# Moving one group of row maxima, splitting the wait at the head of a loop, and using both column halves for the recurrence of a spectral layer

### What does this kernel compute?

```python
# attention, t: (8, 1024, 64)
q = rope(einsum('bse,fe->bsf', ln(t), w_q)); k = rope(einsum('bse,fe->bsf', ln(t), w_k))
att = where(causal, einsum('bqhd,bkhd->bhqk', q, k) / sqrt(64), -inf)
att = softmax(att, axis=-1)                    # needs a maximum of each row
t = t + einsum('bsf,ef->bse', einsum('bhqk,bkhd->bqhd', att, v), w_o)
# spectral layer, u = ln(t); four scales see the first T, T/2, T/4, T/8 tokens
def _stu(u, sigma, phi, Mu, Mpp, Mpm):
    return _compute_spectral(u, sigma, phi, Mpp, Mpm) + _compute_ar_u(Mu, u)
def _compute_ar_u(Mu, u):                      # the recurrence: 3 taps back in time
    out = zeros(...)
    for i in range(3):
        ui = pad(u, ((0, 0), (i, 0), (0, 0)))[:, :sl]
        out = out + einsum('btd,de->bte', ui, Mu[i])
    return out
t = t + sum(stacked * weights)                 # the raw tokens t are added as well
```

### What was edited?

In heads 1 and 3 of a turn "max g" goes from behind step 3's scores to the place before "dR" of step 2. The list becomes S2, j, g, dR, S3, out, row where it was S2, j, dR, S3, g, out, row; "out" so follows three places behind "g", and "row" three behind "dR". At the loop's head the first unit waited for all reads of the turn before; now it waits for all but the last of each engine, and the second unit for the last ones. In the spectral stage the weights of the recurrence are 64 columns wide and no longer 128 with zeros; even tokens (p = 0) go to the lower half of the accumulator and odd ones (p = 1) to the upper half, in turn. The raw tokens alternate the halves by image, and for the three short segments one product covers both parities, so that a group has 24 such products where it had 32.

```diff
     1: [[("max", "i")],
         [("max", "e"), ("max", "k"), ("dT",)],
-        [("max", "j"), ("dR",)],
-        [("max", "g"), ("out",), ("row",)],
+        [("max", "j"), ("max", "g"), ("dR",)],
+        [("out",), ("row",)],
...
-                            elif n == 0:
-                                pe.wait_ge(s_act, it * ACT_BODY + ACT_AHEAD)
-                                pe.wait_ge(s_dve, it * DVE_BODY + DVE_AHEAD)
+                            elif n < 2:
+                                pe.wait_ge(s_act, it * ACT_BODY + (ACT_AHEAD - 1 + n))
+                                pe.wait_ge(s_dve, it * DVE_BODY + (DVE_AHEAD - 1 + n))
...
-        mixu = sb("mixu", [P, 2, NSC, 3, P])
+        mixu = sb("mixu", [P, 2, NSC, 3, C])
...
-                        for p in range(2):
-                            for b in range(2):
-
-                                for i in range(3):
+                        for b in range(2):
+                            for i in range(3):
+                                for p in range(2):
+
                                     f = 2 + p - i + 2 * lo
-                                    pe.matmul(segment(c)[:, 2 * p + b, :], mixu[:, b, scales, i, :],
+                                    pe.matmul(segment(c, slice(C * p, C * p + C))[:, 2 * p + b, :], mixu[:, b, scales, i, 0:C],
                                               uT[:, f:f + 2 * (hi - lo) - 1:2],
-                                              start=(i == 0 and b == 0 and (p == 0 or c == 3) and c != 1), stop=False,
+                                              start=(i == 0 and b == 0 and c != 1), stop=False,
                                               skip_group_check=True)
...
-                        for p in range(2):
-                            for b in range(2):
-
-                                for t in range(lo // C, hi // C):
-                                    pe.matmul(segment(c, slice(0, C))[:, 2 * p + b, C * t - lo:C * t - lo + C],
-                                              traw[:, t, b, :], m.ident[:, p:P:2], start=False, stop=False,
+                        for t in range(lo // C, hi // C):
+                            for p in ((slice(0, 2),) if hi - lo <= P else (slice(0, 1), slice(1, 2))):
+                                for b in range(2):
+
+                                    pe.matmul(segment(c, slice(C * b, C * b + C))[:, 2 * p.start + b:2 * p.stop:2, C * t - lo:C * t - lo + C],
+                                              traw[:, t, b, :], m.ident[:, :].rearrange("q (n p) -> q p n", p=2)[:, p, :],
+                                              start=(c == 3 and C * t == lo and b != p.start), stop=False,
                                               skip_group_check=True)
```

### What did one profiled run look like?

How to read it: one execution, slowest core, us unless ns; L and a number is a source line. 1 busy time by engine, 2 the same in 40 slices (tenths; PEclk the granted TensorE clock), 3 DMA queues, 4 the chain that set the end, 5 groups by cost and what they waited for, 6 DMA issues and landing times. The chain is left out here.

```text
span 3773.6 us, 68487 instructions
## 1 busy us (share of the span) xinstructions
PE 3256.5 (86%) x19595; PEld 2242.2 (59%) x19595; DVE 2501.1 (66%) x4055; ACT 1437.0 (38%) x2188; POOL 2023.1 (54%) x2448
## 2 busy tenths in 40 slices
PE   6336999999999998999999999999989749999998
PEld 1124665556555655655565556656556438888887
DVE  2345677667767776776777677667777657575756
ACT  0001343333334333433433343333434326564645
POOL 0374677667767776776767677767767520000000
PEclk8656999999999999999999999999999869999999
DMA  2635455544554554455455445546766624343343
GB/s 80 165 91 141 124 132 139 141 122 127 143 137 122 139 146 123 127 146 138 125 136 146 122 127 143 143 122 132 152 125 131 130 76 144 114 142 115 126 127 109
DMA packets 289622, 487.65 MB, mean 129 GB/s; under 512 B 95336, under 2 KB 113144, under 8 KB 289304
## 3 DMA queue, kind: packets, MB, share of 16 engines
q1 hardware_dynamic: 257160, 398.26, 39.6%
q0 software_dynamic: 32400, 88.52, 9.5%
HBM read 258.31 MB, written 23.27 MB: 75 GB/s over the span
## 5 line engine op out<-in xcount | busy, mean ns | idle before, releaser
L1110 ACT ACTIVATE attention_probs<-attention_pss 128x896 f32<-128x896 f32 (+4 forms) x768 | 622.0, 810 | 1026.8 <-PE attention_pss L959 903.3
L1043 PE MATMUL attention_psY<-attention_probs,attention_xt 128*64 128x128 f32 (+7 forms) x4386 | 722.8, 443 | 4.8 <-DMA attention_xt<-xt 3.4
L1167 DVE TENSOR_REDUCE attention_mx<-attention_pss 128x2 f32<-128x1024 f32 (+3 forms) x520 | 512.5, 1015 | 247.9 <-remote 192.7
L1295 POOL DMA_INDIRECT attention_gat<-table,attention_idx x585 | 558.9, 955 | 207.8 <-issue 152.0
L959 PE MATMUL attention_pss<-attention_QA,attention_KA 128*128 128x512 f32 (+4 forms) x1536 | 530.6, 405 | 61.1 <-issue 36.0
L1720 DVE SCALAR_TENSOR_TENSOR spectral_eo<-spectral_psE,spectral_sig,spectral_eo 64x512 fp32r<-64x512 f32 x512 | 384.0, 750 | 225.1 <-ACT spectral_eo L1699 218.6
L1284 POOL TENSOR_SCALAR_AFFINE_SELECT attention_probs<-attention_probs 128x128 f32<-128x128 f32 x1024 | 368.4, 373 | 298.1 <-ACT attention_probs L1110 288.3
L1623 PE MATMUL spectral_psE<-spectral_tz,spectral_up 128*128 128x512 f32 (+1 forms) x2304 | 464.6, 359 | 7.6 <-DVE spectral_eo L1720 7.5
L1043 PEld LDWEIGHTS attention_psY<-attention_probs,attention_xt 128*64 128x64 f32 x4386 | 320.9, 148 | 238.7 <-issue 167.5
L1268 POOL TENSOR_TENSOR attention_nat_l<-attention_qk,attention_nat_h 128x512 fp32r<-128x512 f32 x260 | 404.4, 1555 | 97.9 <-ACT attention_nat_h L1129 97.9
L1260 POOL TENSOR_TENSOR attention_qk<-attention_tA,attention_tB 128x512 f32<-128x512 f32 x260 | 402.9, 1561 | 100.1 <-DVE attention_tB L1182 84.0
(11 more groups left out here) (193 smaller groups left out, 3506.0 us busy)
## 6 DMA issues: line engine op xcount, KB each, us to landing
attention_QA<-attention_nat_h SPq DMA_DIRECT2D x520, 128.0 KB
spectral_tz<-phis SPq DMA_DIRECT2D x128, 320.5 KB, 4.7
spectral_tz<-phis SPq DMA_DIRECT2D x128, 320.0 KB, 4.3
attention_xb<-xn SPq DMA_DIRECT2D x66, 512.0 KB
attention_wt<-wsplit SPq DMA_DIRECT2D x66, 512.0 KB
attention_KA<-attention_nat_h SPq DMA_DIRECT2D x260, 128.0 KB
attention_KB<-attention_nat_h SPq DMA_DIRECT2D x260, 128.0 KB
attention_KA<-attention_nat_l SPq DMA_DIRECT2D x260, 128.0 KB
```

Of the source, the lines that this page charges most:

```text
L1043: ins = pe.matmul(psY[C * half:C * half + C, c0:c1], xt[:, kt_, :], probs[:, q + c0:q + c1], start=first, stop=(j == NS - 1), skip_group_c ...
L1110: act.activation(probs[:, pstep[j]:pstep[j] + width], pss[:, slot, lead:lead + width], ACT.Exp, scale=float(E) ** -0.5).then_inc(s_act, 1)
L1167: ins = dve.tensor_reduce(mx_far[:, :, i - 4] if k0 else mx[:, :, i], scores, AX.X, ALU.max)
L1295: pool.indirect_dma_start(gat[:, n, :, :].rearrange("p q c -> p (q c)"), None, d.table.rearrange("r q c -> r (q c)"), bass.IndirectOffsetO ...
```

### What were the times without the change?

| what | value |
|---|---|
| median of three runs | 3764.65 us (3752.88 to 3771.45) |
| profiled execution, its own time | 3775.36 us |
| its span in the profile | 3773.6 us |
| TensorE busy | 3256.5 us (86%) |
| VectorE, ScalarE, GpSimd busy | 2501.1, 1437.0, 2023.1 us |
| mean granted TensorE clock | 0.921 |

### What happened to the run time?

The changed kernel takes 3595.12 us (median of 8 runs, 3588.8 to 3600.6); the kernel before took 3764.09 us in the same comparison.

What follows compares the result with a forecast made beforehand. The prediction took TensorE to set the pace in both changed stages. It summed savings of 28 + 25 + 30 + 10 = 93 us, less a little returning as other waits, about 88, to 3677 us, 8 times in 10 between 3630 and 3730 us.

Steps and rivals of the forecast that it cites:

- the spectral stage: Recurrence and raw tokens: alternating accumulator halves would save 28 us of 36, as shorter products may be bound by weight loads.
- the attention loop: Moved maxima and parted head wait: TensorE idles only in short gaps, whose shortening would save 25 + 30 + 10 us.
- out: Attention loop, wait for the read of "dR": would hang on "g" instead and lose 25 of 72 us.
- row: Attention loop, wait for the maxima: would come a 1.99 us projection later and lose 30 of 39 us.
- the loop's head: Start of each attention loop turn, waits for the last reads: 10 of 20 us over 32 turns would go.
- The way to a slower kernel: Attention loop: late signal of "g" makes "out" wait 2.4 us in 64 places, 3849 us; slower by over 0.5%: 0.04.

### Why was the prediction wrong?

The prediction was 3677 us, 88 us faster; 169 us were measured. It added up 28 us for the spectral stage and 65 us for the attention loop, and it priced the loop by idle time alone: what TensorE no longer waits is what the kernel gains. That step failed, since the busy time of the same matmuls was taken as fixed. **The main cause of the result is TensorE's granted clock.** In the attention loop short gaps of TensorE were followed by stretches at 1.2 GHz in place of 2.4 GHz, and the moved maxima took most of these away: the granted clock of the loop rose from 0.95 to 0.99, and the same matmuls took 36.40 us per half turn (two of the loop's four heads) where they had taken 37.88 us. Over the 64 half turns that is 95 us, against 49 us of idle time less; the spectral stage gave 39 us.

- **The waits before the output projection ("out"), before the transposed maxima ("row") and at the loop's head, counted at 25 + 30 + 10 = 65 us.** As idle time the sum was near, 49 us in the traces, but its parts were not, so that is luck: "out" lost nearly all of its wait, "row" kept much of its own, now for the read of the convolution's unit "dR", and the convolution's unit "dX" began to wait, 30.6 us in 2000 us where it was 6.6. That 49 and 39 us make just the 88 us of the forecast is luck too. What was missing is the 95 us of busy time.
- **The clock is shown in two runs.** With the maxima moved and nothing else the kernel took 3634.57 us, 104 us faster (ratio 0.9722). Against a trace of the old order on the same chip, its half turn had 1.16 us less busy time and 0.14 us less idle time (0.57 us less against another trace of the old order), and what the clock was short of full speed fell by 1.12 us. Over the whole kernel the mean clock was 0.944 to 0.947 in all its executions, where the kernel before had 0.922 to 0.929. With a wait put back before "row" in the changed kernel, the time went up by 0.70% of the kernel before to 3624.95 us, though the idle time per half turn did not grow in its trace (2.54 us against 2.68): it was gathered into one gap of 1.38 us, the clock of the loop fell from 0.99 to 0.98, and the busy time rose by 0.50 us per half turn. The mean clock was 0.934 to 0.937 in all its executions, and 0.945 to 0.950 in those of the changed kernel.
- **The Trainium skill would have given a warning.** "TensorE: Matmul & The Clock Gate", section "A second HAM failure mode: psum-queue depth-cycling", tells of a bf16 kernel that takes turns in PSUM banks, in which short idle times between groups of matmuls made the clock swing between half and full and so cost throughput. This trace agrees: apart from the moments of change the clock stood at 0.50 or 1.00, and the loop's mean was 0.95 with the gaps and 0.99 without most of them. The mean granted clock, 0.921, stood in the profile before from the start, and the prediction did not use it.
- **The loop's head, counted at 10 us of 20.** With this part alone the kernel took 3706.35 us, 33 us faster (ratio 0.9914, interval 0.988 to 0.9948). Both the size of the wait (20 us) and the share of it that would go (half) were too low: on the chip of that run the old order waited 25.7 us in 2000 us of trace, 33 us in 32 turns, and nearly all of it went, down to 3.4 us. In the changed kernel as a whole the scores wait for the last read of "dX" again, 17.6 us in 2000 us (19.4 us with the maxima moved alone); what holds them there was not tried.
- **The spectral stage, counted at 28 us of 36.** The mechanism was right and the size too small: 39 us in the trace, 37 us measured with this part alone (3701.73 us, ratio 0.9907). The prediction feared that weight loads would bound the shorter products; a column of the recurrence came to 0.95 ns, below the 1.05 ns taken from the probability-value products.
- **The way to a slower kernel**, a late signal of the moved maxima ("g") behind "dR", did not come: "out" waited 0.24 us in the place where it had waited 1.23 us, and the reduction of "g" ran straight behind that of "j", the maxima before it. (Its price, 2.4 us in 64 places, is 154 us and not 152.)

What in a gap lowers the clock stays open. Filling one with repeated products did not answer it: with more products of "g" the kernel was 16 us slower (ratio 1.0041), with more of "out" 76 us slower (ratio 1.0211), and each time another gap of over 1 us was left. What the eight traces have in common is this: in the six with a gap before "out" or "row" that came in most half turns and averaged 1.08 to 1.38 us, the clock was short by 0.88 to 2.22 us per half turn; in the two without one, the maxima moved alone and the changed kernel, by 0.40 and 0.23 us, with idle times (2.88 and 2.68 us) inside the range of the six (2.54 to 3.45 us). Within the six the length of the gap does not order the shortfall.

### What carries over to other kernels?

Where TensorE is the bottleneck and the granted clock is below 1 in a stage, a gap can cost more than its length: look at windows of 1 us for slow stretches behind it, and price the gap with the longer busy time that follows. Compare kernels by busy and idle time per turn of the loop and not by the sum of waits, since here waits that were taken away came back elsewhere, in shorter gaps, and the clock did not fall as before. Filling a gap with useless work gained nothing in the two tries here, each of which left another gap.

### What did the runs show of the hardware that was not expected?

The read of "dR" by ScalarE came 3.2 us behind the last of its matmuls in the trace before, and 4.4 us behind it in the trace after (matmuls until 1630.08 us, read at 1634.43 us), though ScalarE was idle and its program waits for nothing else there. ScalarE's timeline after, with the idle time in brackets:

```profile
1634.43 0.22 ACT L1118 ACTIVATE kept_T<-attention_pss 128x64 f32 x1 [6.17 <-remote]
```

The profile names no releaser ("remote"). The reduction of "j" was late in the same way, 1.8 us behind its products in both traces. What delays these reads was not found.

The same attention code stalled in different places in different executions: 48.8 us before "out" in one trace and 2.3 us in another, with 34.9 and 62.3 us before "row". And a gap did not always bring the clock down: in the kernel with the gap put back, one of 1.76 us was followed by windows at 1.00, while the clock fell in 26 stretches between 500 and 2500 us, and in 7 in the changed kernel.
